# Attention and FP4 feed-forward kernel: inverse norms, rotation and buffers of the first eight tiles rearranged

### What is the reference?

```python
qkv = tokens @ qkv_w.T + qkv_b
q, k = rotate(q, sin, cos), rotate(k, sin, cos)
q = q / max(norm(q, axis=-1), 1e-12)      # k in the same way
attn = softmax(q @ k.T * HD ** -0.5)
x = layernorm(x + attn @ v @ out_w.T + out_b)
# then a feed-forward part whose inputs and weights are quantised to FP4 in blocks of 16, and a layernorm
```

### Which lines change?

In the first eight steps the inverse norm is made by VectorE and ScalarE: clamp, reciprocal, ScalarE's square root, and one Newton step of three small VectorE operations. GpSimd does the cosine product, the addition of the rotation, and the low part of q. The split x alternates between `xT_hi`/`xT_lo` and the start of `hqT_hi`/`hqT_lo`, the rotated rows between `rot_c` and half of `x1`, and v is projected into bank BB. The normalisation moves from two steps behind to one. From step 8 on, only tile 7's leftovers differ.

```diff
@@ buffers
+        def rotated(t):
+            return x1[:, 2:4, :].rearrange("p a n -> p (a n)") if t < ATTN and t % 2 else rot_c[:]
+        def x_parts(t):
+            return (hqT_hi[:, 0:DC, :], hqT_lo[:, 0:DC, :]) if t < ATTN and t % 2 else (xT_hi[:], xT_lo[:])
+        def x_free(eng, t):
+            wait(eng, "pe_v", "v", t - 2 if t < ATTN else t - 1)
+        def v_bank(t):
+            return BB if t < ATTN else BA
@@ def rotate_cosine(eng, t):
             wait(eng, "vec_qk", "qk", t)
-            wait(eng, "act_qk", "hi", t - 1)
-            wait(eng, "lo", "lo_q", t - 1)
+            wait(eng, "act_qk", "hi", t - 2 if t < ATTN else t - 1)
+            wait(eng, "lo", "lo_q", t - 2 if t < ATTN else t - 1)
@@ TensorE, def qk_projection(t, t3):
                 wait(pe, "vec_xs", "lo", t)
-                wait(pe, "vec_v", "v", t - 1)
+                if t < ATTN:
+                    wait(pe, "vec_qk", "qk", t - 1)
+                else:
+                    wait(pe, "vec_v", "v", t - 1)
@@ TensorE, def v_projection(t):
-                wait(pe, "vec_qk", "qk", t)
+                if t < ATTN:
+                    wait(pe, "vec_v", "v", t - 1)
+                else:
+                    wait(pe, "vec_qk", "qk", t)
@@ TensorE, step 7
                     if u == ATTN - 1:
-                        if m == 0:
+                        if m == 2:
                             score(0, 0)
+                        if m == 1:
+                            qk_projection(ta, None)
+                            v_projection(ta)
                         if m == 2:
-                            qk_projection(ta, None)
                             score(0, 1)
-                        if m == 3:
-                            v_projection(ta)
@@ ScalarE
+            def square_root(t):
+                if t is None:
+                    return
+                wait(act, "vec_rn", "inverse", t)
+                wait(act, "vec_norm", "norm", t - 2)
+                act.activation(rnorm[:, t % 2, :], ssq[:], ACT.Sqrt).then_inc(S["act_rn"], 1)
@@ ScalarE, steps
                 if u < ATTN:
                     x_high(ta)
-                    qk_high(item(u, 2))
+                    qk_high(tb)
+                    square(ta)
+                    square_root(ta)
                     if u == ATTN - 1:
                         exps(0, 0)
                         exps(0, 1)
-                    square(ta)
                     continue
@@
                 if u == ATTN:
-                    qk_high(item(u, 2))
+                    qk_high(tb)
@@ VectorE
+            def inverse_norms(t):
+                wait(dve, "ssq", "ssq", t)
+                dve.tensor_scalar(ssqc[:], ssq[:], 1e-24, None, ALU.max).then_inc(S["rn"], 1)
+                wait(dve, "rn", "clamp", t)
+                dve.reciprocal(ssq[:], ssqc[:]).then_inc(S["vec_rn"], 1)
+                y = rnorm[:, t % 2, :]
+                wait(dve, "act_rn", "sqrt", t)
+                dve.tensor_tensor(ssq[:], y, y, ALU.mult).then_inc(S["vec_rn"], 1)
+                wait(dve, "vec_rn", "square", t)
+                dve.scalar_tensor_tensor(ssq[:], ssq[:], -0.5, ssqc[:], ALU.mult, ALU.mult).then_inc(S["vec_rn"], 1)
+                wait(dve, "vec_rn", "factor", t)
+                dve.scalar_tensor_tensor(y, ssq[:], 1.5, y, ALU.add, ALU.mult).then_inc(S["rn"], 1)
@@ VectorE, steps
                 if u < ATTN:
-                    normalise(before)
-                    add_v_bias(tb)
-                    rotate_sine(tb)
                     split_x(ta)
-                    if before is not None:
-                        low_parts(dve, before)
+                    normalise(tb)
+                    add_qk_bias(ta)
                     if tb is not None:
-                        rotate_cosine(dve, tb)
-                        rotate(dve, tb)
-                    add_qk_bias(ta)
+                        low_part(dve, tb, 1)
                     squared_norms(ta)
+                    add_v_bias(ta)
+                    rotate_sine(ta)
+                    inverse_norms(ta)
                     continue
+                if u == ATTN:
+                    normalise(tb)
+                    low_part(dve, tb, 1)
...
-                else:
-                    normalise(before)
-                    rotate_sine(tb)
-                    low_parts(dve, before)
-                    rotate_cosine(dve, tb)
-                    rotate(dve, tb)
...
-                if u == ATTN:
-                    low_parts(dve, tb)
@@ GpSimd, steps
                 if u < ATTN:
-                    inverse_norms(ta)
+                    rotate_cosine(pool, ta)
+                    if tb is not None:
+                        low_part(pool, tb, 0)
+                    rotate(pool, ta)
                     continue
+                if u == ATTN:
+                    low_part(pool, tb, 0)
```

More of the change, by code:

```diff
@@ L99, in attention_and_fp4_ffn @@
         rnorm = sb("rnorm", [P, 2, 2 * H])
-        qkn = rot_c[:].rearrange("p (h d) -> p h d", d=HD)
         qk16 = sb("qk16", [P, 2, 2 * QK_SHIFT], F16)
@@ L181, in attention_and_fp4_ffn @@
             "pe_wg": ["t"], "pe_wd": ["a", "b"],
-            "act_xs": ["hi"], "act_sq": ["square"], "act_qk": ["hi"],
+            "act_xs": ["hi"], "act_sq": ["square"], "act_rn": ["sqrt"], "vec_rn": ["inverse", "square", "factor"], "act_qk": ["hi"],
             "act_exp": [f"e{j}{p}" for j in range(KB) for p in range(2)],
@@ L197, in attention_and_fp4_ffn @@
             "rot_c": ["rot_c"], "rot": ["rot"], "lo": ["lo_k", "lo_q"],
-            "pool_rn": ["clamp", "rnorm"],
+            "rn": ["clamp", "rnorm"],
             "pool_xb": ["xb"],
@@ L243, in high_slots, with rotated_heads @@
                 .rearrange("p w (h s d) -> p w h s d", s=4, d=HD)[:, :, :, 0:2, :]
+        def rotated(t):
+            return x1[:, 2:4, :].rearrange("p a n -> p (a n)") if t < ATTN and t % 2 else rot_c[:]
+        def rotated_heads(t):
+            return rotated(t).rearrange("p (h d) -> p h d", d=HD)
+        def x_parts(t):
[4 more added lines that the diff above has]
+            return BB if t < ATTN else BA
         def sums_rows(dram, a, rows_a_head, row):
@@ L251, in sums_rows, with low_part @@
                 .rearrange("h (i n) -> h i n", n=GH * NQ // P)
[L253 to L261, removed]
+        def low_part(eng, t, which):
+            slots = slice(0, 4, 3) if which == 1 else slice(2, 4)
+            heads = slice(which * H, (which + 1) * H)
+            wait(eng, "act_qk", "hi", t)
+            if which == 0:
+                wait(eng, "lo", "lo_k", t)
+            dst = qk16[:, t % 2, which * K_BASE:(which + 1) * K_BASE]\
+                .rearrange("p (h s d) -> p h s d", s=4, d=HD)[:, :, slots, :]
+            eng.tensor_tensor(dst, rotated_heads(t)[:, heads, :][:, :, None, :].broadcast_to([P, H, 2, HD]),
+                              high_slots(t)[:, which, :, :, :], ALU.subtract).then_inc(S["lo"], 1)
         def rotate_cosine(eng, t):
             wait(eng, "vec_qk", "qk", t)
-            wait(eng, "act_qk", "hi", t - 1)
-            wait(eng, "lo", "lo_q", t - 1)
+            wait(eng, "act_qk", "hi", t - 2 if t < ATTN else t - 1)
+            wait(eng, "lo", "lo_q", t - 2 if t < ATTN else t - 1)
             table = cosb[:, t % KB:t % KB + 1, :].broadcast_to([P, 2 * H, HD])
-            eng.tensor_tensor(rot_c[:].rearrange("p (h d) -> p h d", d=HD), qk[:].rearrange("p (h d) -> p h d", d=HD),
-                              table, ALU.mult).then_inc(S["rot_c"], 1)
+            eng.tensor_tensor(rotated_heads(t), qk[:].rearrange("p (h d) -> p h d", d=HD), table, ALU.mult)\
+               .then_inc(S["rot_c"], 1)
         def rotate(eng, t):
@@ L275, in rotate @@
             wait(eng, "rot_s", "rot_s", t)
-            eng.tensor_tensor(rot_c[:], rot_c[:], rot_s[:], ALU.add).then_inc(S["rot"], 1)
+            eng.tensor_tensor(rotated(t), rotated(t), rot_s[:], ALU.add).then_inc(S["rot"], 1)
         def weight_shape(w):
@@ L332, in _ @@
             sp.dma_start(sinb[:], rope_sin.rearrange("p (t d) -> p t d", t=KB)).then_inc(d_table, 16)
-            for dst, src in ((ident[:], identity), (y2[:], out_wT.rearrange("(c p) n -> p c n", p=P)),
+            for dst, src in ((ident[:], identity), (x1[:, 0:DC, :], out_wT.rearrange("(c p) n -> p c n", p=P)),
                              (outb[:], out_b.partition_broadcast(P))):
@@ L356, in _ @@
                     sp.dma_start(sums_rows(rS, a, 1, 0), sums[:, a % 2, :]).then_inc(d_rsum[a % 2], 16)
-                for t in (u - 2, u - 1):
-                    if (u < ATTN and t == u - 2) or (u > ATTN and t == u - 1) or u == ATTN:
-                        transpose(t)
+                transpose(u - 1)
                 t = item(u, C0)
@@ L530, in qk_projection @@
                 wait(pe, "vec_xs", "lo", t)
-                wait(pe, "vec_v", "v", t - 1)
+                if t < ATTN:
+                    wait(pe, "vec_qk", "qk", t - 1)
```

(75 more changed lines are left out.)

### What does the profiler show before the change?

How to read it: one execution, slowest core, us unless ns; L and a number is a source line. 1 busy time by engine, 2 the same in 40 slices (tenths; PEclk the granted TensorE clock), 3 DMA queues, 4 the chain that set the end, 5 groups by cost and what they waited for, 6 DMA issues and landing times.

```text
span 1599.3 us, 30753 instructions
## 1 busy us (share of the span) xinstructions
PE 1501.0 (94%) x10548; PEld 812.6 (51%) x10548; DVE 1229.8 (77%) x2757; ACT 1331.7 (83%) x1773; POOL 904.3 (57%) x807
## 2 busy tenths in 40 slices
PE   4778889999999999999999999999999999999886
PEld 3322235555555555555555555555555555545676
DVE  6756667787887878787887888888888787666885
ACT  2479789998998899999998999888998999999432
POOL 6745556665666666665676666665666664111322
PEclk9999999999999999999999999999999999999988
DMA  3412322223223222223223222323223221111100
GB/s 105 90 43 61 77 64 53 69 71 68 63 59 71 68 74 58 64 71 68 65 58 71 68 74 55 68 71 68 61 61 71 68 63 55 38 40 41 49 29 14
DMA packets 235243, 99.27 MB, mean 62 GB/s; under 512 B 158544, under 2 KB 226256, under 8 KB 235088
## 3 DMA queue, kind: packets, MB, share of 16 engines
q1 hardware_dynamic: 234656, 96.45, 24.0%
q10 hardware_dynamic: 432, 0.85, 0.2%
HBM read 38.01 MB, written 25.69 MB: 40 GB/s over the span
## 4 chain that ended last, share of the span: by engine, by line
PE 71%; ACT 11%; DVE 8%; issue 7%; SPq 1%; DMA 1%; POOL 0%; ACTq 0%; POOLq 0%; DVEq 0%
PE bank L429 30%; PE pv L421 21%; PE scores L406 14%; ACT prob L683 8%; PE bank L439 3%; PE scores L429 1%; DVE rot_c L919 1%; DVE x_v L850 1%; PE bank L436 1%; DMA osum<-inverse_sums 1%; ACT xT_hi L691 1%; DVE xT_lo L874 1%; ACT qk L709 1%; DVE h L855 1%; ACT rot_s L698 0%
## 5 line engine op out<-in xcount | busy, mean ns | idle before, releaser
L683 ACT ACTIVATE prob<-scores 128x1024 f32<-128x1024 f32 x1024 | 994.6, 1026 | 99.1 <-PE scores L406 94.8
L421 PE MATMUL pv<-prob,vbuf 128*32 128x512 f32 x4096 | 503.4, 604 | 0.0
L406 PE MATMUL scores<-qT,kT 64*128 64x512 f16 x2048 | 333.2, 386 | 28.8 <-ACT prob L683 26.5
L1209 POOL TENSOR_TENSOR rnorm<-ssqc,mhalf 128x32 f32<-128x32 f32 x64 | 355.4, 5554 | 5.4
L1236 POOL TENSOR_TENSOR ve<-mv,epsb 128x1 f32<-128x1 f32 x128 | 59.9, 468 | 408.9 <-DVE mv L958 314.4
L406 PEld LDWEIGHTS scores<-qT,kT 64*128 64x128 f16 x2048 | 80.9, 93 | 354.9 <-ACT prob L683 246.7
L421 PEld LDWEIGHTS pv<-prob,vbuf 128*32 128x32 f32 x4096 | 104.6, 109 | 247.2 <-issue 245.3
L260 POOL TENSOR_TENSOR qk<-rot_c,qk 128x512 f16<-128x512 f32 x112 | 131.2, 1192 | 156.8 <-ACT qk L709 156.8
L429 PE MATMUL bank<-wgu_hi,xqT_hi 128*128 128x352 f32 x456 | 168.4, 369 | 0.0
L429 PE MATMUL bank<-wgu_hi,xqT_lo 128*128 128x352 f32 x456 | 147.2, 323 | 0.0
L429 PE MATMUL bank<-wgu_lo,xqT_hi 128*128 128x352 f32 x456 | 147.0, 322 | 0.0
(11 more groups left out here) (122 smaller groups left out, 2910.1 us busy)
## 6 DMA issues: line engine op xcount, KB each, us to landing
attn_outT<-osb SPq DMA_DIRECT2D x64, 256.0 KB, 2.0
xT_s<-in_xT SPq DMA_DIRECT2D x64, 128.0 KB, 2.2
oraw<-attn_outT SPq DMA_DIRECT2D x128, 64.0 KB
osum<-inverse_sums SPq DMA_DIRECT2D x128, 64.0 KB
xb<-in_x SPq DMA_DIRECT2D x64, 128.0 KB, 2.6
out<-y SPq DMA_DIRECT2D x64, 128.0 KB, 2.4
h<-in_gate_up_w SPq DMA_DIRECT2D x11, 128.0 KB, 2.1
kT<-qk SPq DMA_TRANSPOSE x64, 3.2
```

The lines of the kernel that those rows point to most:

```text
L406: last = pe.matmul(scores[:, p, ab, :], kT[rows, k_pair + p, j * P:(j + 1) * P], qT[rows, q_pair + p, :], start=True, stop=True, tile_posi ...
L421: last = pe.matmul(pv[r:r + 2 * HD, :], values, prob[:, (a * KB + j) % 3, hh, :], start=j == 0, stop=j == KB - 1, tile_position=(0, r))
L683: act.activation(prob[:, (a * KB + j) % 3, 2 * p:2 * p + 2, :], scores[:, p, :, :], ACT.Exp, scale=SM_SCALE).then_inc(S["act_exp"], 1)
L1209: pool.tensor_tensor(rnorm[:, t % 2, :], ssqc[:], mhalf[:].broadcast_to([P, 2 * H]), ALU.pow)\
```

### How long did it take before?

| what | value |
|---|---|
| median of 3 executions | 1599.85 us (1597.23 to 1601.23) |
| the profiled execution, its time | 1601.05 us |
| its span in the trace | 1599.3 us |
| mean granted TensorE clock | 0.985 of full speed |
| busy PE, DVE, ACT, POOL | 1501.0, 1229.8, 1331.7, 904.3 us |
| `pow` on POOL for the norms (L1209) | 64 times, 5554 ns each |
| first projection starts / tile 7's starts | 11.59 us / 60.55 us |
| exponentials on ACT (L683) | 1024 times, 1026 ns each |

### What did the forecast say?

The prediction took a loop of dependent work in the first eight steps as the bound: exponentials about 9 us later, 1 us for GpSimd's slowing, some 2 us back in step 8, sum about +8 us: 1607.5 us, range 1602 to 1613.

### Faster or slower?

The kernel now needs 0.93% more time.

The changed kernel takes 1613.38 us (median, 1612.81 to 1618.9) against 1599.63 us for the kernel before on the same chip (1597.23 to 1601.23): 13.75 us more. The ratio is 1.0093 with a 95% interval of 1.0076 to 1.011 (the two medians alone divide to 1.0086). That is slower, in the direction that was forecast, and 0.38 us above the range.

What follows compares the result with a forecast made beforehand.

Steps and rivals of the forecast that it cites:

- a loop of dependent work sets the pace: First eight steps: no engine is short of throughput; one turn of dependent operations takes 7.03 us and grows by 0.8 us.
- VectorE's order gates the split: First eight steps: the next x's split waits for VectorE's program order, so second buffers and the free bank don't help.
- the inverse norm takes about 1.4 us: First eight steps, before the next split: 1.4 us added, 0.61 us of normalisation removed; seven turns grow by 5.6 us.
- GpSimd's three operations may slow VectorE somewhat: First eight steps: GpSimd's three 128x512 rotation operations a tile fit in the turn but may slow VectorE; 1 us added.
- the third pair of exponentials would start 9 us later: Step 7: exponentials come behind the root and a 1.28 us table switch; the third pair, at 70.07 us, moves about 9 us.
- step 8 gives 2 us back: Step 8: some 2 us are regained because VectorE has less left over and the keys have landed.
- ScalarE's order then carries the shift to the end: From step 8 on: ScalarE's program order passes the remaining delay on to the kernel's end, about +8 us.
- The other side: Steps 8 and 9: ScalarE's idle time absorbs the late start, ending at 1597 us; chances: faster 0.06, within 0.3% 0.18.
- The sum of +8 us: Whole kernel: the forecast's terms together make it about 8 us slower; slower by over 0.3% had chance 0.76.

### Why the direction was right and the size too small

The main cause of the 13.75 us is the loop of the first eight steps. A turn, from one tile's projection to the next, takes 9.09 us instead of 7.03, and tile 7's projection starts 13.73 us later. Of the 2.06 us a turn, 1.31 are two of VectorE's small operations waiting for GpSimd operations that the change put beside them. With those GpSimd operations cut to 16 columns the turn was 7.78 us, tile 7's projection started 8.39 us earlier, and the time was 1604.86 us in one run against 1613.38. The other 0.75 us are the inverse norm itself, which VectorE now does in front of the split of the next x.

- *That a loop of dependent work sets the pace, and that VectorE's order gates the split.* This held: from the clamp to the split the inverse norm stands in the chain of waits at 2.66 us, against the 0.61 us of the normalisation that left it. No wait for a buffer stands in that chain, but no run took the second buffers away. With the inverse norm moved behind the split the turn fell to 7.97 us and the time to 1609.73 us (ratio 1.0048 to the kernel before), not to the 6.4 us that a turn without it and without waits for GpSimd was put at. The chain then went through VectorE's own program, the inverse norm included, and in it the clamp still took 1.25 us and two large operations took longer beside GpSimd's than in the changed kernel (1.37 us for 0.68, 1.00 for 0.68).
- *That the inverse norm takes about 1.4 us: 0.2 for the clamp, 0.35 for the reciprocal, 0.3 for the root, 0.2 for each Newton operation.* As durations of the operations alone these held: 0.17 and 0.35 us for clamp and reciprocal, 0.29 for the root with its hand-overs, 0.19 for each Newton operation, and with GpSimd cut down a turn of 7.78 us against the 7.03 + 0.8 = 7.83 of the forecast.
- *That GpSimd's three operations may slow VectorE somewhat, 1 us in all.* This is the step that failed, a mis-sized term. It had no row behind it, and it measured 1.31 us in each of six turns and 0.5 in the first, 8.39 us by tile 7's projection. A VectorE operation that is held ends just behind the GpSimd operation, so the wait has the length of what is left of that operation: the 128x32 clamp took 1.13 us instead of 0.17 and the first Newton product 0.55 instead of 0.19. With VectorE's and GpSimd's low parts moved ahead of the bias and of the cosine product, and no work changed, the clamp was back at 0.18 us and the turn at 8.27 us. The trace of the kernel before could have given the size: in it a 128x16 clamp of 0.17 us took 0.49 us beside GpSimd's 128x512 operations.
- *That the third pair of exponentials would start 9 us later, and that step 8 gives 2 us back.* The pair started 17.78 us later, 13.73 of it from the turns and 4.05 behind them, where 5.6 and 3.4 were forecast; with GpSimd cut down it started at 78.50 us, 8.43 us later. The 4.05 us can be read off the traces. With the order of step 7 changed alone the pair came 1.01 us later behind tile 7's projection, and nothing of that was left when unit 0 ended (time ratio 0.9993, 0.9977 to 1.0008). Tile 7's own clamp, reciprocal and root take 1.70 us (80.25 to 81.95), with the clamp held as well, and the table load takes 1.28. Those two were not tried apart. By ScalarE's copy of unit 1's output the delay is 16.14 us, so 1.6 us came back.
- *That ScalarE's order then carries the shift to the end.* This held in the main: +13.83 us at ScalarE's copy of the last attention unit's output, +13.75 us in the medians. The delay moves by a few us on the way, in both directions in different kernels, and why was not settled.
- *The other side, that idle time in steps 8 and 9 absorbs the late start.* Apart from those 1.6 us it didn't happen: in step 9 ScalarE waits 5.10 us for scores in both kernels. By the chain of waits that wait hangs on VectorE's weight work and gate work, which come behind a split that waits for ScalarE's own high part of x, so it moves along with the delay.

The sum of +8 us comes out of its terms, 9 - 2 + 1, only with the 1 us outside the 9. The direction was not luck, as the part of the turn that was priced from rows came out at 0.75 us for 0.8. But without the waits for GpSimd the loss would have been small: in the one run with GpSimd cut down 2.72 us against the median of the kernel before, and 4.98 at the copy of the last unit.

The Trainium skill's page "SBUF — State Buffer", section "SBUF: two separate sides", says that VectorE and GpSimd share a pair of ports as an exclusive lock, which whichever starts first has for its whole instruction, and that a VectorE operation takes part in a two-port mode or with two SBUF inputs. The trace agrees for the first Newton product (two inputs), which ended 0.04 or 0.05 us behind GpSimd's operation. It agrees for the clamp (one input, ended 0.04 us behind) if that ran in a two-port mode, which the trace doesn't show. It doesn't agree for GpSimd's power in the kernel before, and there the measurement decides: the power ran 6.00 us at a time, and VectorE's products of two SBUF tensors beside it took 0.69 us, against 0.68 us in the changed kernel with GpSimd idle.

### What carries over to other kernels?

Work moved to GpSimd can be charged to VectorE: look at what stands in VectorE's program at the moment when each GpSimd operation runs, and price a small VectorE operation beside it at the rest of the GpSimd operation, not at its own length. Look for such a pair in the trace of the kernel before, where the same kind of operation may already be seen long and short. A held operation counts as busy, so idle time doesn't show it; its length against its own length elsewhere does.

An operation that is slow but isn't waited for (the 6 us power, used two steps later) costs nothing in the loop, and replacing it by short ones in front of the operation that gates the next tile puts them on the chain: 0.75 us a turn here, with nothing held. More buffers can help only where the chain shows a wait for a buffer, and here it showed VectorE's order.

### What did the runs show of the hardware?

- A VectorE clamp or product of 128x32, 0.17 to 0.19 us by itself, took 0.55 to 1.25 us when a GpSimd `tensor_tensor` of 128x512 was running, and ended 0.04 or 0.05 us behind it in every such pair of the first eight tiles, in the three kernels where GpSimd worked at full width. With GpSimd's operations cut to 16 columns none was running then, and the two took 0.17 and 0.19 us.
- Not every operation is held. In the changed kernel VectorE's 128x32 reciprocal started at 54.05 us, while GpSimd's addition ran from 53.94 to 55.20 us, and took 0.35 us, the same as where GpSimd was idle.
- GpSimd is held in turn: its cosine product took 1.26 us in the first tile and 1.64 to 1.67 us later, when VectorE's low part of k ran beside it, and 1.27 to 1.29 us once that was moved away. In the kernel before its 128x32 clamp took 0.29 us in the first tile and 0.66 to 0.70 us in the next ones, beside a VectorE product of 128x512.
- GpSimd's power held up nothing that was looked at: VectorE's 128x512 products took 0.69 us while it ran for 6.00 us, and a 128x16 clamp took 0.17 us beside it.
